# Softmax sum, reciprocal and division of a rotary attention in halves of eight heads, on one Trainium2 chip

## The chip, the cores and the metric

The kernel runs on all eight cores of one Trainium2 chip. Each core has five engines that run side by side, each with its own in-order queue: TensorE (PE, with its weight loads shown as PEld), VectorE (DVE), ScalarE (ACT), GpSimd (POOL) and SyncE (SP, which here only starts transfers). Engines are ordered against each other by semaphores alone. Every core takes 8 of the 64 batches and exchanges nothing with the others. The metric is the device time in microseconds of the slowest core; lower is better.

## The reference, cut to what matters

The model is a small tower: a graph convolution over 75 nodes, then four blocks, each followed by a residual and a layer norm. The change is in the third, a causal attention with rotary positions, 16 query heads of width 64 that share one key and value head, over 64 tokens of a batch:

```
q = x @ wq.T ; kv = x @ wkv.T ; k, v = split(kv)
q = rmsnorm(rope(q)) ; k = rmsnorm(rope(k))
scores = einsum('bqgtd,bqgsd->bqgts', q, k) * scale
scores = where(mask, scores, NEG)
attn = softmax(scores, axis=-1)
out = einsum('bqgts,bqgsd->bqgtd', attn, v)
return out @ wo.T
```

## The kernel before, in words

A core holds 512 tokens. They are worked on as 2 chunks (c = 0, 1) of 256 tokens, and each chunk as 2 blocks of 128 tokens, so there are 4 blocks (n = 0 to 3). A block is two batches of 64 tokens; its score tile is 128 rows by 16 heads by 64 keys, which lies in two PSUM banks of 8 heads each. So nearly all work of the attention is already told apart by block n and half h (heads 0 to 7, heads 8 to 15).

All queues are an order written out by hand, as lists of calls at the end of each engine's program. There is no loop over blocks that sets it, and no planner. A call waits on its semaphores at the head of its engine's queue, so whatever stands behind it waits too.

One block of the attention passes through these steps:

- `scores(n, h)` (PE, L1003 adds the mask, L1007 the products) fills bank h and signals `scores_done`. It waits for `e_ready` of the block before, as the bank is used again, and the first of a chunk waits for `kT_ready` and for all eight `q_sum_ready` of its chunk.
- `scores_max(n, h)` (DVE, L1888), `exp_bias(n, h)` (POOL, L640) and `softmax_exp(n, h)` (ACT, L1446, 8 instructions, one for each head) turn a half into exponentials in `p_sc[:, n % 2]`, and signal `e_ready`.
- `softmax_sum(n)` (DVE): a sum over the keys of all 16 heads (L1898) and a reciprocal (L1901) into `p_inv`, signalling `inv_ready`.
- `softmax_divide(n)` (POOL, L646) multiplies all 16 heads of `p_sc` by `p_inv` and signals `p_ready`.
- `weights_T(n)` (PE, L1019) waits for `p_ready`, then for each half for `vw_ready` (the copies of `copy_values`, as it writes into the same banks), and transposes 4 pairs of heads for each half.
- `copy_pT(n)` (ACT, L1456) copies the two halves to `pT`, and `values_out(n)` (PE, L1030) multiplies them with `vw`, the values already multiplied with the output weights (`values(n, r)`, PE L992, then `copy_values(n)`, DVE L1894).
- `take_out(c)` (DVE, L1905) adds the residual when both blocks of a chunk are done; `rotary_norm` and `moe_norm` (DVE) with `root` (POOL) are the layer norms behind it, and the last block, a mixture of experts, follows.

The queries of a chunk come from a second chain, woven between the first: `queries(c, p)` (PE, L967 and L969) for a pair p of heads into one of two banks, once `q_roped` says that the pair two before it has been read; `square(c, p)` (ACT, L1402); `rope(c, p)` (DVE, L1882), which waits for the square of its own pair and for `rope_add` of the pair two before; `rope_add(c, p)` (POOL, L633); and `query_norms(c, p)` (PE, L982). `keys`, `key_products`, `key_add`, `key_root` and `key_scale` do the same for the key, and `rows_low(c)` (DVE, L1859) readies the tokens for `queries(c, 0)`.

`keep_busy` (PE, L707) is a number of matmuls whose result nobody reads, put between the others. They take their time whether or not anybody waits.

Of the kernel before, what the change touches and what calls it, by code (L numbers as in the profile page):

```python
# [20 lines left out]
ALU = mybir.AluOpType  # L21
ACT = mybir.ActivationFunctionType
AX_X = mybir.AxisListType.X


P = 128
CORES = 8
BATCHES = 64
SEQ = 64
# [21 lines left out]
HEADS = 16  # L51
# [97 lines left out]
def build(nc, t):  # L149

    with ExitStack() as ctx:
        def sb(name, shape, dt=F32):
            return ctx.enter_context(nc.sbuf_tensor(name, shape, dt))

        def sem(name):
            return ctx.enter_context(nc.semaphore(name))
# [148 lines left out]
        p_sum = sb("p_sum", [P, 2, HEADS])  # L305
        p_inv = sb("p_inv", [P, 2, HEADS])
        p_sc = sb("p_sc", [P, 2, HEADS * SEQ])
# [83 lines left out]
        scores_done, max_ready, neg_ready, e_ready = sem("scores_done"), sem("max_ready"), sem("neg_ready"), sem("e_ready")  # L391
        inv_ready, p_ready, pT_done, pT_ready = sem("inv_ready"), sem("p_ready"), sem("pT_done"), sem("pT_ready")
# [17 lines left out]
        mm, go, vec = nc.tensor.matmul, nc.scalar.activation, nc.vector  # L410
# [4 lines left out]
        def blocks_of(ap, width=D):  # L415

            return ap[:, 0:CHUNK_BLOCKS * width].rearrange("p (j d) -> p j d", d=width)
# [12 lines left out]
        def some_heads(half):  # L430

            return slice(half * HEADS // 2, (half + 1) * HEADS // 2)

        y_halves = (slice(0, 2 * ROWS), slice(2 * ROWS, P))
        y_rows = y_ps[:, 0:GROUP_PAIRS * V].rearrange("p (m v) -> p m v", v=V)

# [7 lines left out]
        def wait_if(eng, name, count):  # L444
            if count > 0:
                eng.wait_ge(name, count)
# [26 lines left out]
        def _(pool):  # L473
            order = Chain(pool, pool_order)
            tt = pool.tensor_tensor
# [108 lines left out]
            def root(name, c, eps=EPS_LN):  # L584

                pool.wait_ge(stat_ready[name], c + 1)
                order(pool.tensor_scalar(ln_var[c][:], ln_mv[c][:, :, 1], eps, None, ALU.add))
                order.wait()
                tt(ln_rstd[c][:], ln_var[c][:], half_neg[:, 0:CHUNK_BLOCKS], ALU.pow).then_inc(root_ready[name], 1)
# [27 lines left out]
            def key_add(c):  # L617

                pool.wait_ge(k_read, c + 1)
                order(tt(k_t[:], k_t[:], k_s[:], ALU.add))  # L620
                order.wait()
                pool.sem_inc(k_sum_ready, 1)
                order(tt(k_g[:], k_t[:], over_blocks(qk_gain[:]), ALU.mult))
# [7 lines left out]
            def rope_add(c, p):  # L631
                pool.wait_ge(q_roped, c * PAIRS + p + 1)
                tt(qr[c][:, p], rope_cs[p % 2][:, 0], rope_cs[p % 2][:, 1], ALU.add).then_inc(q_sum_ready, 1)  # L633

            def exp_bias(n, h):

                c, j = divmod(n, CHUNK_BLOCKS)
                pool.wait_ge(q_rms_ready, c + 1)
                pool.wait_ge(max_ready, 2 * n + h + 1)
                tt(p_neg[:, n % 2, some_heads(h)], p_max[:, n % 2, some_heads(h)],  # L640
                   q_neg[c][:, j * HEADS:(j + 1) * HEADS][:, some_heads(h)], ALU.mult).then_inc(neg_ready, 1)

            def softmax_divide(n):
                pool.wait_ge(inv_ready, n + 1)
                probs = p_sc[:, n % 2].rearrange("p (h s) -> p h s", s=SEQ)
                tt(probs, probs, p_inv[:, n % 2].unsqueeze(2).to_broadcast([P, HEADS, SEQ]), ALU.mult).then_inc(p_ready, 1)  # L646

            def gap_power(c):

# [21 lines left out]
            root("lat2", 1)  # L671
            exp_bias(1, 0)
            exp_bias(1, 1)
            softmax_divide(0)
            key_add(1)
            rope_add(1, 0)
            rope_add(1, 1)
# [4 lines left out]
            rope_add(1, 5)  # L682
            rope_add(1, 6)
            rope_add(1, 7)
            softmax_divide(1)
            exp_bias(2, 0)
            exp_bias(2, 1)
            exp_bias(3, 0)
            exp_bias(3, 1)
            softmax_divide(2)  # L690
            root("rot", 0)
            softmax_divide(3)
            root("moe", 0)
            root("rot", 1)
            gap_power(0)
# [6 lines left out]
        def _(pe):  # L702
# [308 lines left out]

            def weights_T(n):

                pe.wait_ge(p_ready, n + 1)
                for half in range(2):
                    pe.wait_ge(vw_ready, min(n + 1, BLOCKS - 1) * 2 + half + 1)
                    for p in range(PAIRS // 2):
                        at = (half * PAIRS // 2 + p) * P
                        ins = nc.tensor.transpose(values_ps[half][:, p * P:(p + 1) * P], p_sc[:, n % 2, at:at + P], ident[:])  # L1019
                    ins.then_inc(pT_done, 1)  # L1020
# [172 lines left out]
            queries(1, 2)  # L1193
            query_norms(1, 1)
            weights_T(0)
            queries(1, 3)
            query_norms(1, 2)
# [12 lines left out]
            scores(2, 0)  # L1210
            scores(2, 1)
            weights_T(1)
            keep_busy(q_ps[0], 4)
            values_out(0)
# [327 lines left out]
        def _(dve):  # L1542
            order = Chain(dve, dve_order)
            tt, stt, ts = vec.tensor_tensor, vec.scalar_tensor_tensor, vec.tensor_scalar
# [76 lines left out]
            def stats(name, c, source=res):  # L1621

                for j in range(CHUNK_BLOCKS):
                    order(vec.bn_stats(ln_stat[c][:, j], source[c][:, j]))
                order.wait()
                for j in range(CHUNK_BLOCKS):
                    ins = vec.bn_aggr(ln_mv[c][:, j], ln_stat[c][:, j])
                ins.then_inc(stat_ready[name], 1)
# [225 lines left out]
            def lattice_norm(c):  # L1854
                normed("lat2", c, lambda j: x_lat[c][:, j])

            def rows_low(c):
                dve.wait_ge(mT_high, c + 1)
                tt(mT_hl[c][D:P], rows_ps[c][D:P, 0:CT], mT_hl[c][D:P].bitcast(F32), ALU.subtract).then_inc(mT_ready, 1)  # L1859
# [16 lines left out]
            def rope(c, p):  # L1876

                n = c * PAIRS + p
                dve.wait_ge(q_sq_ready, n + 1)
                wait_if(dve, q_sum_ready, n - 1)  # L1880
                split = "p s (b t) -> p s b t"
                tt(rope_cs[p % 2][:].rearrange(split, t=SEQ),  # L1882
                   q_ps[p % 2][:].rearrange("p (s n) -> p s n", s=2).rearrange(split, t=SEQ),
                   trig_f[:].unsqueeze(2).to_broadcast([P, 2, CB, SEQ]), ALU.mult).then_inc(q_roped, 1)

            def scores_max(n, h):
                dve.wait_ge(scores_done, 2 * n + h + 1)
                vec.tensor_reduce(p_max[:, n % 2, some_heads(h)], score_ps[h][:].rearrange("p (q s) -> p q s", s=SEQ),  # L1888
                                  AX_X, ALU.max).then_inc(max_ready, 1)

            def copy_values(n):
                for r in range(2):
                    dve.wait_ge(vw_done, 2 * n + r + 1)
                    vec.tensor_copy(vw[:, 2 * n + r], values_ps[r][:]).then_inc(vw_ready, 1)  # L1894

            def softmax_sum(n):
                dve.wait_ge(e_ready, 2 * n + 2)
                order(vec.tensor_reduce(p_sum[:, n % 2], p_sc[:, n % 2].rearrange("p (h s) -> p h s", s=SEQ), AX_X, ALU.add))  # L1898
                order.wait()
                wait_if(dve, p_ready, n - 1)  # L1900
                vec.reciprocal(p_inv[:, n % 2], p_sum[:, n % 2]).then_inc(inv_ready, 1)  # L1901

            def take_out(c):
                dve.wait_ge(o_done, (c + 1) * CHUNK_BLOCKS)
                tt(res[c][:], blocks_of(out_ps), x_lat[c][:, :, 0], ALU.add).then_inc(o_read, 1)  # L1905
                dve.wait_ge(o_read, c + 1)
                stats("rot", c)

            def rotary_norm(c):

                normed("rot", c, lambda j: x_rot[c][:, j])
                dve.wait_ge(norm_ready["rot"], c + 1)
                stats("moe", c, x_rot)
# [121 lines left out]
            fold_biases()  # L2035
            lattice_norm(1)
            scores_max(1, 0)
            rows_low(1)
            softmax_sum(0)
            scores_max(1, 1)  # L2040
            key_products(1)
            rope(1, 0)
# [3 lines left out]
            rope(1, 2)  # L2046
            rope(1, 3)
            rope(1, 4)
            rope(1, 5)
            softmax_sum(1)  # L2050
            rope(1, 6)
            rope(1, 7)
            scores_max(2, 0)
            copy_values(2)
            scores_max(2, 1)
            scores_max(3, 0)
            softmax_sum(2)
            scores_max(3, 1)
            take_out(0)
            copy_values(3)  # L2060
            softmax_sum(3)
            rotary_norm(0)
            moe_norm(0)
            take_out(1)
# [131 lines left out]
```

## Time and profile before

| what | value |
|---|---|
| median of 3 runs | 308.81 us (307.71 to 308.85) |
| the profiled execution's own time | 308.27 us |
| its span on the slowest core (core 4), first to last instruction | 306.5 us |
| spans of the eight cores | 302.7 to 306.5 us |
| PE busy | 292.5 us (95%), 2305 matmuls |
| DVE busy | 223.9 us (73%), 526 instructions |
| ACT busy | 180.5 us (59%), 401 instructions |
| POOL busy | 148.2 us (48%), 216 instructions |
| chain that ended last | PE 77%, DVE 12%, ACT 4%, issue 3%, DMA 2% |

The profiled execution's 308.27 us are its span of 306.5 us and 1.8 us that lie around it. Busy shares are means over the whole span: the first 200 us or so are the graph convolution, and the rotary attention that the change touches fills only about 220 us to 284 us. Its limits are read from there. "issue" is time in which an engine waited for nothing that the profile shows. An idle time's releaser is the event that came last by the profile. Matmul ends are modelled, and some records of single matmuls are missing.

### The profile page before, as it was taken

What the parts mean: (1) busy time and instruction counts of PE and PEld (TensorE: products, weight loads), DVE (VectorE), ACT (ScalarE), POOL (GpSimd) and SP (SyncE); (2) the same over time, 40 slices, a digit from 0 to 9 for tenths busy, and PEclk for the clock granted to TensorE, in tenths of its full rate; (3) what the DMA queues carried; (4) which work ended last, traced back from release to release, by engine and by line L of the source; (5) the groups of instructions that cost most, each with busy time, mean ns of one, the idle gap of its engine ahead of it and who ended that gap; (6) DMA issues with size and microseconds to landing.
All of it is one profiled execution on the core that took longest, in us unless ns stands there. A gap on an engine that the chain in (4) does not pass through costs nothing.

```text
span 306.5 us, 6249 instructions; the slowest of 8 cores (302.7 to 306.5 us)
## 1 busy us (share of the span) xinstructions
PE 292.5 (95%) x2305; PEld 243.8 (80%) x2309; DVE 223.9 (73%) x526; ACT 180.5 (59%) x401; POOL 148.2 (48%) x216
## 2 busy tenths in 40 slices
PE   6899999999999999999999999999899999999992
PEld 4799999999989899798998988447466767678772
DVE  3647597988888888565686787778886378657785
ACT  1476768677766767685768675202132387595450
POOL 3016586767567666546455555011171229515311
PEclk9999999999999999999999999999999599999997
DMA  7980000000000000000000000000000000000000
GB/s 133 301 291 20 4 0 1 2 0 2 0 0 3 0 3 0 0 2 0 2 1 3 0 1 2 0 2 0 2 0 2 2 2 0 2 2 2 0 3 17
DMA packets 4139, 6.21 MB, mean 20 GB/s; under 512 B 1642, under 2 KB 2880, under 8 KB 3854
## 3 DMA queue, kind: packets, MB, share of 16 engines
q1 hardware_dynamic: 3678, 5.24, 6.0%
q10 hardware_dynamic: 432, 0.59, 0.9%
q8 instruction: 18, 0.29, 0.4%
q14 instruction: 11, 0.09, 0.1%
HBM read 5.69 MB, written 0.13 MB: 19 GB/s over the span
## 4 chain that ended last, share of the span: by engine, by line
PE 77%; DVE 12%; ACT 4%; issue 3%; DMA 2%; SPq 0%; POOLq 0%; POOL 0%; DVEq 0%; ACTq 0%
PE bank L736 13%; PE bank L738 12%; PE bank L723 6%; PE bank L752 5%; PE bank L921 5%; PE bank L750 5%; PE bank L749 5%; PE bank L1007 3%; PE bank L992 3%; PE bank L707 2%; PE bank L714 2%; PE bank L913 2%; DMA mix<-in_mix_dram 2%; DVE res L1971 2%; PE bank L967 1%
## 5 line engine op out<-in xcount | busy, mean ns | idle before, releaser
L1592 DVE TENSOR_TENSOR ah_l<-bank,ah_h 128x450 fp32r<-128x450 f32 (+1 forms) x88 | 53.7, 610 | 38.1 <-ACT ah_h L1283 37.0
L518 POOL TENSOR_TENSOR prod<-prod,abar 128x450 f32<-128x450 f32 (+1 forms) x44 | 45.7, 1039 | 67.3 <-ACT prod L1291 67.3
L736 PE MATMUL bank<-mix,h_sb 128*128 128x150 f32 x336 | 71.6, 294 | 0.6 <-ACT h_sb L1276 0.6
L1283 ACT ACTIVATE ah_h<-bank 128x450 fp32r<-128x450 f32 (+1 forms) x88 | 47.0, 534 | 42.0 <-PE bank L738 40.3
L738 PE MATMUL bank<-mix,h_sb 97*128 97x150 f32 x336 | 70.4, 290 | 0.0
L736 PEld LDWEIGHTS bank<-mix,h_sb 128*128 128x128 f32 x336 | 56.9, 189 | 5.6 <-ACT h_sb L1276 0.9
L738 PEld LDWEIGHTS bank<-mix,h_sb 97*128 97x128 f32 x336 | 53.4, 190 | 0.0
L1276 ACT ACTIVATE h_sb<-bank 128x512 f32<-128x512 f32 (+1 forms) x86 | 50.7, 595 | 1.8
L526 POOL TENSOR_TENSOR prod<-prod 128x444 f32<-128x444 f32 x41 | 40.2, 979 | 5.9
L723 PE MATMUL bank<-w_hl,y_hl 128*128 128x512 f32 (+1 forms) x86 | 38.0, 446 | 0.5 <-DVE w_hl L1576 0.5
L749 PE MATMUL bank<-ah_h,w_h 128*128 128x450 f32 (+1 forms) x88 | 36.2, 412 | 0.0
L752 PE MATMUL bank<-ah_l,w_h 128*128 128x450 f32 (+1 forms) x88 | 32.7, 372 | 0.8 <-DVE ah_l L1592 0.8
L750 PE MATMUL bank<-ah_h,w_l 128*128 128x450 f32 (+1 forms) x88 | 32.0, 364 | 0.0
L1603 DVE SCALAR_TENSOR_TENSOR prod<-bank,neg_b,abar 128x450 f32<-128x450 f32 (+1 forms) x44 | 29.2, 663 | 0.2
L1291 ACT ACTIVATE prod<-bank,bn_bias 128x450 f32<-128x450 f32 (+1 forms) x44 | 27.2, 618 | 1.7 <-DVE sT L1616 1.4
L1616 DVE TENSOR_REDUCE sT<-prod 128x12 f32<-128x456 f32 (+2 forms) x44 | 27.3, 621 | 0.0
L707 PE MATMUL bank<-ones 128*128 128x256 bf16 x171 | 24.9, 295 | 1.2 <-POOL ones L479 1.2
L1446 ACT ACTIVATE p_sc<-bank,p_neg,q_rms 128x64 f32<-128x64 f32 x64 | 19.7, 439 | 4.0 <-POOL p_neg L640 3.9
L707 PEld LDWEIGHTS bank<-ones 128*128 128x128 bf16 x171 | 17.4, 105 | 5.4 <-issue 1.4
L752 PEld LDWEIGHTS bank<-ah_l,w_h 128*128 128x128 f32 x88 | 16.5, 188 | 4.1 <-DVE ah_l L1592 2.8
L633 POOL TENSOR_TENSOR qr<-rope_cs 128x256 f32<-128x256 f32 x16 | 11.4, 730 | 14.7 <-DVE rope_cs L1882 14.7
L750 PEld LDWEIGHTS bank<-ah_h,w_l 128*128 128x128 f32 x88 | 16.6, 189 | 1.8
(256 smaller groups left out, 493.0 us busy)
## 6 DMA issues: line engine op xcount, KB each, us to landing
lat_w<-in_lat_w_dram SPq DMA_DIRECT2D x1, 1024.0 KB, 8.5
vw<-in_q_w_dram SPq DMA_DIRECT2D x1, 1024.0 KB, 8.4
rows<-in_rows_dram SPq DMA_DIRECT2D x1, 516.0 KB, 7.6
pT<-in_w_blocks_dram ACTq DMA_DIRECT2D x2, 256.0 KB, 5.1
vw<-in_e_w_dram SPq DMA_DIRECT2D x1, 512.0 KB, 9.3
x_t<-in_x_dram SPq DMA_DIRECT2D x1, 281.2 KB, 7.6
p_sc<-in_mask_dram SPq DMA_DIRECT2D x1, 256.0 KB, 8.6
e_w<-in_e_w_dram SPq DMA_DIRECT2D x1, 256.0 KB, 9.2
```

The source lines that it names most:

```text
L518: ins = tt(nodes, nodes, abar[:].unsqueeze(1).to_broadcast([CH, width // V, V]), ALU.mult)
L526: tt(both[:, :, :, 0:FOLD], both[:, :, :, 0:FOLD], both[:, :, :, V - FOLD:V], ALU.add).then_inc(folded, 1)
L707: mm(ps[:, IDLE_AT:IDLE_AT + 2 * P], ones_bf[:, 0:P], ones_bf, start=start, stop=True, skip_group_check=True)
L723: mm(h0_ps[part][0:rows_n, :], y_hl[:, g % 2, at:at + rows_n], w0_hl[:, (k % 2) * HALF * CH:(k % 2 + 1) * HALF * CH], start=True, stop=Tru ...
L736: mm(ah_ps[pair][:, at:at + 2 * V], h0_sb[:, u % 2, 0, chans], mix[:, 0], start=(q == 0), stop=False, skip_group_check=True)
L738: ins = mm(ah_ps[pair][:, at + V:at + TV], h0_sb[0:REST, u % 2, 1, chans], mix[0:REST, 1], start=False, stop=True, skip_group_check=True)
L749: mm(out, w1_h[:], high, start=True, stop=False)
L750: mm(out, w1_l[:], high, start=False, stop=False)
L752: mm(out, w1_h[:], low, start=False, stop=True).then_inc(z_done, 1)
L1276: go(h0_sb[0:rows_n, u % 2, part, :], h0_ps[part][0:rows_n, :], ACT.Relu).then_inc(h0_ready, 1)
L1283: go(ah_h[:, pair, 0:width], ah_ps[pair][:, 0:width], ACT.Copy).then_inc(ah_high, 1)
L1592: tt(ah_l[:, pair, 0:width], ah_ps[pair][:, 0:width], ah_h[:, pair, 0:width].bitcast(F32), ALU.subtract).then_inc(ah_ready, 1)
```

## The change

Four functions get a half as a second argument or work by halves.

`softmax_sum(n, h)` sums and inverts 8 heads, as soon as `e_ready` counts that half (2n + h + 1, before: both halves). `inv_ready` and `p_ready` now count halves. `softmax_divide(n, h)` divides 8 heads when their reciprocal is there. `weights_T(n)` waits for `p_ready` of each half ahead of the 4 transposes of that half. On POOL the two halves of a division stand where the whole stood. On DVE the second half of a sum stands where the whole stood, and the first half some calls ahead of it: before `rows_low(1)` for block 0, between `rope(1, 4)` and `rope(1, 5)` for block 1, before `scores_max(3, 0)` for block 2, and before `copy_values(3)` for block 3.

```diff
--- before.py
+++ after.py
@@ -431,6 +431,10 @@
 
             return slice(half * HEADS // 2, (half + 1) * HEADS // 2)
 
+        def head_rows(n, half):
+
+            return p_sc[:, n % 2].rearrange("p (h s) -> p h s", s=SEQ)[:, some_heads(half)]
+
         y_halves = (slice(0, 2 * ROWS), slice(2 * ROWS, P))
         y_rows = y_ps[:, 0:GROUP_PAIRS * V].rearrange("p (m v) -> p m v", v=V)
 
@@ -640,10 +644,11 @@
                 tt(p_neg[:, n % 2, some_heads(h)], p_max[:, n % 2, some_heads(h)],
                    q_neg[c][:, j * HEADS:(j + 1) * HEADS][:, some_heads(h)], ALU.mult).then_inc(neg_ready, 1)
 
-            def softmax_divide(n):
-                pool.wait_ge(inv_ready, n + 1)
-                probs = p_sc[:, n % 2].rearrange("p (h s) -> p h s", s=SEQ)
-                tt(probs, probs, p_inv[:, n % 2].unsqueeze(2).to_broadcast([P, HEADS, SEQ]), ALU.mult).then_inc(p_ready, 1)
+            def softmax_divide(n, h):
+                pool.wait_ge(inv_ready, 2 * n + h + 1)
+                probs = head_rows(n, h)
+                tt(probs, probs, p_inv[:, n % 2, some_heads(h)].unsqueeze(2).to_broadcast([P, HEADS // 2, SEQ]),
+                   ALU.mult).then_inc(p_ready, 1)
 
             def gap_power(c):
 
@@ -671,7 +676,8 @@
             root("lat2", 1)
             exp_bias(1, 0)
             exp_bias(1, 1)
-            softmax_divide(0)
+            softmax_divide(0, 0)
+            softmax_divide(0, 1)
             key_add(1)
             rope_add(1, 0)
             rope_add(1, 1)
@@ -682,14 +688,17 @@
             rope_add(1, 5)
             rope_add(1, 6)
             rope_add(1, 7)
-            softmax_divide(1)
+            softmax_divide(1, 0)
+            softmax_divide(1, 1)
             exp_bias(2, 0)
             exp_bias(2, 1)
             exp_bias(3, 0)
             exp_bias(3, 1)
-            softmax_divide(2)
+            softmax_divide(2, 0)
+            softmax_divide(2, 1)
             root("rot", 0)
-            softmax_divide(3)
+            softmax_divide(3, 0)
+            softmax_divide(3, 1)
             root("moe", 0)
             root("rot", 1)
             gap_power(0)
@@ -1011,8 +1020,8 @@
 
             def weights_T(n):
 
-                pe.wait_ge(p_ready, n + 1)
                 for half in range(2):
+                    pe.wait_ge(p_ready, 2 * n + half + 1)
                     pe.wait_ge(vw_ready, min(n + 1, BLOCKS - 1) * 2 + half + 1)
                     for p in range(PAIRS // 2):
                         at = (half * PAIRS // 2 + p) * P
@@ -1893,12 +1902,12 @@
                     dve.wait_ge(vw_done, 2 * n + r + 1)
                     vec.tensor_copy(vw[:, 2 * n + r], values_ps[r][:]).then_inc(vw_ready, 1)
 
-            def softmax_sum(n):
-                dve.wait_ge(e_ready, 2 * n + 2)
-                order(vec.tensor_reduce(p_sum[:, n % 2], p_sc[:, n % 2].rearrange("p (h s) -> p h s", s=SEQ), AX_X, ALU.add))
-                order.wait()
-                wait_if(dve, p_ready, n - 1)
-                vec.reciprocal(p_inv[:, n % 2], p_sum[:, n % 2]).then_inc(inv_ready, 1)
+            def softmax_sum(n, h):
+                dve.wait_ge(e_ready, 2 * n + h + 1)
+                order(vec.tensor_reduce(p_sum[:, n % 2, some_heads(h)], head_rows(n, h), AX_X, ALU.add))
+                order.wait()
+                wait_if(dve, p_ready, 2 * (n - 2) + h + 1)
+                vec.reciprocal(p_inv[:, n % 2, some_heads(h)], p_sum[:, n % 2, some_heads(h)]).then_inc(inv_ready, 1)
 
             def take_out(c):
                 dve.wait_ge(o_done, (c + 1) * CHUNK_BLOCKS)
@@ -2035,8 +2044,9 @@
             fold_biases()
             lattice_norm(1)
             scores_max(1, 0)
+            softmax_sum(0, 0)
             rows_low(1)
-            softmax_sum(0)
+            softmax_sum(0, 1)
             scores_max(1, 1)
             key_products(1)
             rope(1, 0)
@@ -2046,19 +2056,22 @@
             rope(1, 2)
             rope(1, 3)
             rope(1, 4)
+            softmax_sum(1, 0)
             rope(1, 5)
-            softmax_sum(1)
+            softmax_sum(1, 1)
             rope(1, 6)
             rope(1, 7)
             scores_max(2, 0)
             copy_values(2)
             scores_max(2, 1)
+            softmax_sum(2, 0)
             scores_max(3, 0)
-            softmax_sum(2)
+            softmax_sum(2, 1)
             scores_max(3, 1)
             take_out(0)
+            softmax_sum(3, 0)
             copy_values(3)
-            softmax_sum(3)
+            softmax_sum(3, 1)
             rotary_norm(0)
             moe_norm(0)
             take_out(1)
```

## Rows read from the trace of the kernel before

**Rows 1.** Spans and mean granted clock of two of the cores

```profile
core 4: 306.5 us, clock 0.984
...
core 6: 302.7 us, clock 0.998
```

**Rows 2.** Chain of waits, 220 us on, core 4: start, us, what

```profile
263.64 0.40 issue
...
275.70 2.18 PE bank L707 x20
...
283.98 0.30 DVE res L1905
```

**Rows 3.** PE in order of time: start, us, operation, tiles, shapes, count, idle before

```profile
251.14 0.39 PE L967 MATMUL bank<-ah_l,q_wh 128*128 128x256 f32 x1
...
255.11 1.09 PE L1019 MATMUL bank<-ident,p_sc 128*128 128x128 f32 x8
...
260.20 0.38 PE L967 MATMUL bank<-ah_l,q_wh 128*128 128x256 f32 x1
...
260.78 1.03 PE L992 MATMUL bank<-wo_w,v_diag 128*128 128x512 f32 x2
...
261.64 0.38 PE L955 MATMUL bank<-ident,k 128*128 128x128 f32 x2
...
262.52 1.13 PE L992 MATMUL bank<-wo_w,v_diag 128*128 128x512 f32 x2
...
280.88 1.09 PE L1019 MATMUL bank<-ident,p_sc 128*128 128x128 f32 x8
```

**Rows 4.** PE's weight loads in order of time, around 264 us

```profile
263.71 0.10 PEld L1003 LDWEIGHTS bank<-mask_bf,ident_bf 128*128 128x128 bf16 x1 [0.90 <-issue]
```

**Rows 5.** DVE in order of time, 248 to 278 us

```profile
249.56 0.43 DVE L1859 TENSOR_TENSOR ah_l<-bank,ah_l 64x256 fp32r<-64x256 f32 x1 [0.35 <-ACT ah_l L1398]
...
251.56 0.69 DVE L1888 TENSOR_REDUCE p_max<-bank 128x8 f32<-128x512 f32 x1
...
258.77 1.38 DVE L1882 TENSOR_TENSOR rope_cs<-bank,trig_f 128x512 f32<-128x512 f32 x2 [0.88 <-ACT diag L1402]
...
260.07 1.21 DVE L1898 TENSOR_REDUCE p_sum<-p_sc 128x16 f32<-128x1024 f32 x1
...
261.31 0.25 DVE L1901 RECIPROCAL p_inv<-p_sum 128x16 f32<-128x16 f32 x1
...
261.48 1.22 DVE L1882 TENSOR_TENSOR rope_cs<-bank,trig_f 128x512 f32<-128x512 f32 x2
...
277.34 1.22 DVE L1898 TENSOR_REDUCE p_sum<-p_sc 128x16 f32<-128x1024 f32 x1 [0.51 <-ACT p_sc L1446]
```

**Rows 6.** DVE groups, shapes apart: operation, shapes, count, busy us, mean ns

```profile
L1696 DVE RECIPROCAL gate_inv<-gate_sum 128x2 f32<-128x2 f32 x2 | 0.3, 166 | 0.1
```

**Rows 7.** POOL in order of time, 252 to 279 us

```profile
252.55 1.90 POOL L646 TENSOR_TENSOR p_sc<-p_sc,p_inv 128x1024 f32<-128x1024 f32 x1
...
257.93 1.42 POOL L633 TENSOR_TENSOR qr<-rope_cs 128x256 f32<-128x256 f32 x2
...
262.19 1.41 POOL L633 TENSOR_TENSOR qr<-rope_cs 128x256 f32<-128x256 f32 x2 [1.22 <-DVE rope_cs L1882]
...
266.02 0.20 POOL L640 TENSOR_TENSOR p_neg<-p_max,q_neg 128x8 f32<-128x8 f32 x1 [0.57 <-DVE p_max L1888]
...
274.76 1.90 POOL L646 TENSOR_TENSOR p_sc<-p_sc,p_inv 128x1024 f32<-128x1024 f32 x1
...
278.93 1.90 POOL L646 TENSOR_TENSOR p_sc<-p_sc,p_inv 128x1024 f32<-128x1024 f32 x1 [1.28 <-DVE p_inv L1901]
```

**Rows 8.** POOL groups of the whole span, shapes apart

```profile
L526 POOL TENSOR_TENSOR prod<-prod 128x444 f32<-128x444 f32 x41 | 40.2, 979 | 5.9
```

**Rows 9.** Instructions of line 1638 on x_rot: ns min/median/max, first and last start

```profile
L1638 DVE TENSOR_SCALAR x_rot<-res,ln_mv,ln_rstd x4: 223/306/1976, 278.8 to 287.4; 128x64 f32<-128x64 f32 x4
```

**Rows 10.** Busy us in one stretch of core 4, with the granted clock (PEclk)

```profile
238.40:245.20 6.80, 6.33 (x50) 5.22 (x50) 2.32 (x9) 2.65 (x10) 1.14 (x3) 0.50 0.00 1
```

## The prediction

> **What bounds the kernel now.** I looked at the cores first: core 4 ends last and its trace is the one read here; core 6 ends 3.8 us ahead of it, with a mean granted clock of 0.998, where core 4 has 0.984 [rows 1]. Then I read the chain of waits from 220 us on. From there to 283.98 us it lies on PE nearly without a break, and passes to DVE only when `take_out(1)` picks up the last output [rows 2]. So the question for every step is when PE gets to it, and whether PE then waits.
>
> PE seldom waits, because of `keep_busy`. Twenty of these matmuls fill 2.18 us ahead of `weights_T(2)` [rows 2], and they are spent whether the division is done or not. Then I read DVE, POOL and ACT in order of time for 248 to 284 us, and set each `inv_ready` and `p_ready` beside the moment when PE asks for it:
>
> - Block 0: divided from 252.55 to 254.45 [rows 7]. It can't start much earlier, as `exp_bias(1, 1)` stands ahead of it on POOL and waits for the maximum that starts at 251.56 [rows 5]. PE transposes from 255.11 on [rows 3], 0.6 us after it.
> - Block 2: divided from 274.76 to 276.66 [rows 7], 1.2 us before PE is through its twenty fillers (275.70 to 277.88 [rows 2]).
> - Block 3: the sum starts at 277.34, when the last exponentials are there [rows 5]; the division runs from 278.93 to 280.83 [rows 7]; the transposes start at 280.88 [rows 3]. This is the one place where the softmax looks late. But PE has only just come out of `values_out(2)` there, behind ten more fillers, so the two are a tie, not a wait.
>
> The second reading is where PE does wait. `scores(2, 0)` needs all eight `rope_add` of chunk 1. The last two run 262.19 to 263.60 [rows 7], and the mask's weights are loaded at 263.71 [rows 4]; the chain has 0.40 us of "issue" there [rows 2]. How long had PE been free? `values(2, 0)` began at 260.78 and the next matmul at 261.64, so such a pair takes 0.86 [rows 3]. `values(2, 1)` began at 262.52 [rows 3], its first matmul some 0.1 late, so PE was free at about 263.45. Its slack here is about 0.3 us, and the rotary chain on DVE and POOL is the bound.
>
> **The prices.** Half a sum reads 512 elements. Half of the whole, 1.22 [rows 5], is 0.61, the lower bound; the maximum over the same 128x512 takes 0.69, from PSUM [rows 5], the upper bound. I take 0.69, since a fixed part can't be halved. The reciprocal took 0.25 for 16 columns [rows 5] and 0.17 for 2 [rows 6]; for 8 columns I take 0.21 between these. With 0.03 between the two (260.07 plus 1.21, then 261.31) half a `softmax_sum` is 0.93, two are 1.86 against 1.49: 0.37 us more DVE time for a block (0.13 to 0.45 by the bounds).
>
> The Trainium skill ("VectorE: DVE Perf Modes", the section on the TRN2 errata) says that Vector instructions with a source in SBUF pay a fixed latency each, so that many small ones pay it many times: it speaks against this change. With its fixed term of some 150 cycles at 0.96 GHz half a sum is an estimated 0.69 us and a whole 1.22, and the trace's 1.22 agrees; by a plain halving the delay below would be 0.08 smaller.
>
> Half a division has 512 elements. Half of 1.90 [rows 7] is 0.95, the lower bound; 444 elements took 0.98 [rows 8]. The line from there to 1.90 at 1024 gives 1.09 at 512; in proportion 444 elements would give 1.13, the upper bound. I take 1.12, so a pair costs 2.20 with 0.04 of overlap, 0.30 more than now (nothing to 0.35).
>
> **Block 0.** `softmax_sum(0, 0)` now stands ahead of `rows_low(1)`, where DVE idled 0.35 us, from 249.2 [rows 5]. It runs from about there to 250.1; `rows_low(1)` moves from 249.56 to about 250.05 and ends at 250.5. Behind it waits `queries(1, 0)`, which PE starts only at 251.14, behind `scores(1, 1)` [rows 3], so this costs nothing. The other half ends near 251.35, and the maximum moves from 251.56 to about 251.4. POOL gains 0.2 from this and loses 0.3 by the split: `key_add(1)` and the `rope_add`s behind it come about 0.1 us late. `weights_T(0)` has 0.6 to spare.
>
> **Block 1, the term that counts.** The first half of the sum goes between `rope(1, 4)` and `rope(1, 5)`. These two run back to back from 258.77 to 260.15 [rows 5]. `queries(1, 7)` waits for `rope(1, 5)`, since it writes into the bank that this reads, and PE takes it up at 260.20 [rows 3], right when it is released: there is no cover. In the changed kernel `rope(1, 4)` starts 0.14 later, as its `rope_add(1, 2)` (the first of the pair at 257.93 [rows 7]) inherits POOL's delay; then half a sum, of which all but 0.14 of overlap lies ahead of `rope(1, 5)`, adds 0.79. So `rope(1, 5)` and `queries(1, 7)` come 0.92 us late, at about 261.12. Behind `queries(1, 7)` stand `values(2, 0)`, `keys_T(1)`, two `query_norms`, `values(2, 1)` and `scores(2, 0)`, all on PE with no gap between them: PE is free at 263.45 + 0.92 = 264.37.
>
> The other arm: the second half of the sum puts `rope(1, 6)` at 261.83 (now 261.48 [rows 5]), and the last `rope_add` ends at about 263.95, 0.35 late. So the bound changes sides: `scores(2, 0)` used to wait for POOL and now waits for PE's own delayed queue. From mask weights at 263.71, which now load under the matmul before, to a free PE at 264.37, it comes 0.66 us late.
>
> After that everything hangs on it. The maximum, `exp_bias(2, 0)` (at 266.02, after 0.57 of idle [rows 7]), the exponentials, the value copies that `weights_T(1)` waits for, and the PE queue with its fillers all follow `scores(2, 0)`. The split division of block 1 starts 0.35 late and ends 0.65 late, at 266.1, still ahead of the shifted `exp_bias(2, 0)` at 266.7.
>
> **Blocks 2 and 3.** `softmax_divide(2, 0)` stays behind `exp_bias(3, 1)` on POOL, so nothing comes earlier, and the 0.3 it adds lies under the fillers, with 0.9 left. Block 3 does gain: without the shift, half the division could start at 277.95 and all be done at 280.15, not 280.83. But PE comes out of its fillers and `values_out(2)` at 280.9. The gain is at most the 0.05 between 280.83 and 280.88. Ahead of the second half, `copy_values(3)` is pushed back 0.9 us to 277.7, and `weights_T(2)`, which writes into its banks, starts at 277.88, where the fillers end [rows 2]: covered, with 0.2 to spare, and more once PE has shifted. If it weren't, each tenth missing would be a tenth on the end.
>
> **The sum.** 0.66 us on the profiled 308.27 gives 308.9. The profiled execution lies 0.54 below the median of the runs, 308.81; on the median it is 309.5. With the bounds (0.1 for the sum, 0.05 for the reciprocal, 0.3 for POOL below and 0.1 above, 0.1 for the slack, and 0.3 for what the trace doesn't show) it is +0.1 to +1.2, or 308.9 to 310.0.
>
> **Rivals.**
>
> *The last block pays it back.* If the tie at 280.88 hides a real wait, and PE could have gone through the transposes earlier, 0.7 us come back, and the sum is about zero: 308.1 to 308.8. For it: division end and transposes are 0.05 apart. Against it: the fillers before and after are fixed, and `values_out(2)` ends there as well. Or the delay in block 1 is covered by something unseen, with the same result.
>
> *The shared port.* On `x_rot` one of four equal instructions took 1976 ns, not 223 to 306 [rows 9]; it was held until 280.87, and the division on POOL ended at 280.83. If the half reciprocals are held like this, the one of (1, 0) falls under `rope_add(1, 4)` and waits for its end, up to 0.7 more ahead of `rope(1, 5)`: 309.5 plus 0.7, or 310.2. Against it: the sum at 260.07, under a running `rope_add`, took 1.21 and the one at 277.34, with POOL idle, 1.22 [rows 5].
>
> The Trainium skill ("SBUF — State Buffer", the section on the two sides of SBUF) has the same rule: one port pair is shared by VectorE and GpSimd as an exclusive lock for a whole instruction, taken by Vector operations in a two-port mode or with two SBUF inputs. By it the smaller division would free `x_rot` sooner; PE ends later than that norm either way.
>
> *The clock, on the slower side.* PE would now stand still for 0.9 us at 260.2, between query norms of two columns each, so that it does less from 258 to 262 us. On core 4 the granted clock was 0.50 (1.2 GHz) from 238.4 to 245.2 [rows 10], right behind a stretch of one-column matmuls and an idle 0.47 us; core 6 kept 2.4 GHz and ended 3.8 us earlier [rows 1]. If a core that ends late falls to the low level at 260 us, half of the low stretch is lost, 1.7 us for half as long a one and 3.4 for as long: 311.2 to 312.9. It decides if the stall at 260.2 brings the low level on a core that ends late. Against it: PE waits and does query norms in this stretch already, and core 4 kept the full clock there.
>
> **How the numbers follow.** Forecast 0.70 (308.9 to 310.0), paid back or covered 0.13, port 0.07, clock 0.10. The predicted time is 309.5. The range, 308.2 to 311.2, leaves out most of the clock's tenth and the bottom of the first rival. A measurement of this kernel can tell 0.5%, 1.5 us: below 307.3 lies nearly nothing, 0.03; above 310.35 lie the clock and the upper edge of the port, 0.13; the rest, 0.84, is no change that can be told.
>
> **What would show it.** Half sums of 0.69 and half divisions of 1.1 us; `rope(1, 5)` starting some 0.9 later than `rope(1, 4)`'s end, and PE idle for about 0.9 us ahead of `queries(1, 7)`; no idle time before `scores(2, 0)`; `weights_T` never waiting for a half; division of block 3 done well before PE asks. The forecast is wrong if the time from `queries(1, 7)` to `scores(2, 0)` shrinks, if `weights_T(3)` starts earlier counted from `scores(2, 0)`, or if a new stretch at 1.2 GHz appears behind 260 us.

## The result, and the profile after

| | kernel before | changed kernel |
|---|---|---|
| median | 308.25 us (306.76 to 309.81, 20 runs) | 309.30 us (308.39 to 311.65, 20 runs) |
| ratio | | 1.0038, 95% interval 1.0022 to 1.0055 |
| the profiled execution's span, slowest core | 306.5 us (core 4) | 307.1 us (core 5) |
| DVE busy, instructions | 223.9 us, 526 | 224.0 us, 534 |
| POOL busy, instructions | 148.2 us, 216 | 148.5 us, 220 |

The ratio is worth 1.2 us (0.7 to 1.7) on 308.25. It is a small loss, inside the 0.5% that was forecast as "no change", and the predicted 309.5 us lies 0.2 us from the median. That nearness is in part luck. The forecast started from 308.81, the median of 3 runs, which is 0.56 us above that of 20, and added 0.66 us, which is half a microsecond too little and lies just below the interval; the two errors make up for each other. Some executions, of the kernel before too, show cores of a whole die at a low clock and take 19 us or more longer; the ratios and the counts of cores below leave them out. Most of what follows is about the half microsecond that the forecast lacked.

The spans and mean granted clocks of the changed kernel, its last core and its first:

```profile
core 5: 307.1 us, clock 0.982
...
core 2: 303.0 us, clock 0.997
```

DVE in order of time on core 5, around the place where the first half of the sum now stands (start, us, operation, tiles, shapes, count, idle before; these answer to [rows 5]):

```profile
249.23 0.68 DVE L1907 TENSOR_REDUCE p_sum<-p_sc 128x8 f32<-128x512 f32 x1
249.94 0.20 DVE L1910 RECIPROCAL p_inv<-p_sum 128x8 f32<-128x8 f32 x1
250.18 0.43 DVE L1868 TENSOR_TENSOR ah_l<-bank,ah_l 64x256 fp32r<-64x256 f32 x1
...
251.59 0.69 DVE L1897 TENSOR_REDUCE p_max<-bank 128x8 f32<-128x512 f32 x1
...
258.94 0.69 DVE L1891 TENSOR_TENSOR rope_cs<-bank,trig_f 128x512 f32<-128x512 f32 x1 [0.95 <-POOL qr L637]
259.55 0.68 DVE L1907 TENSOR_REDUCE p_sum<-p_sc 128x8 f32<-128x512 f32 x1
260.26 0.20 DVE L1910 RECIPROCAL p_inv<-p_sum 128x8 f32<-128x8 f32 x1
260.38 0.65 DVE L1891 TENSOR_TENSOR rope_cs<-bank,trig_f 128x512 f32<-128x512 f32 x1
260.95 0.68 DVE L1907 TENSOR_REDUCE p_sum<-p_sc 128x8 f32<-128x512 f32 x1
```

Before, the two `rope` calls ran back to back from 258.77 to 260.15. Now 260.38 is the start of the second. PE on the same core (answers to [rows 3] and [rows 4]):

```profile
255.21 1.09 PE L1028 MATMUL bank<-ident,p_sc 128*128 128x128 f32 x8
...
261.09 0.39 PE L976 MATMUL bank<-ah_l,q_wh 128*128 128x256 f32 x1 [0.65 <-DVE rope_cs L1891]
...
261.67 1.02 PE L1001 MATMUL bank<-wo_w,v_diag 128*128 128x512 f32 x2
262.53 0.38 PE L964 MATMUL bank<-ident,k 128*128 128x128 f32 x2
...
263.40 1.12 PE L1001 MATMUL bank<-wo_w,v_diag 128*128 128x512 f32 x2
264.37 0.38 PE L1012 MATMUL bank<-mask_bf,ident_bf 128*128 128x512 bf16 x1
264.68 1.09 PE L1016 MATMUL bank<-k_diag,qr 128*64 128x128 f32 x16
...
281.55 1.09 PE L1028 MATMUL bank<-ident,p_sc 128*128 128x128 f32 x8
```

PE stands still ahead of `queries(1, 7)` (L976 at 261.09) until `rope(1, 5)` is done. From there to the mask of `scores(2, 0)` at 264.37 nothing waits: the 0.40 us of "issue" of [rows 2] are gone, and the bound has changed sides as forecast. Core 5 came 0.10 us late to the start of `weights_T(0)` (255.21, not 255.11), so all further comparison counts from there. In the kernel before the same products began here:

```profile
264.05 1.09 PE L1007 MATMUL bank<-k_diag,qr 128*64 128x128 f32 x16 [0.40 <-POOL qr L633]
```

That is 8.94 us after `weights_T(0)` before and 9.47 after: +0.53. `weights_T(3)` came at 25.77 and comes at 26.34: +0.57. Nothing is gained in block 3.

POOL on the same core (answers to [rows 7]), and the groups of the half operations (ns min/median/max, first and last start):

```profile
252.59 2.05 POOL L650 TENSOR_TENSOR p_sc<-p_sc,p_inv 128x512 f32<-128x512 f32 x2
...
262.51 1.41 POOL L637 TENSOR_TENSOR qr<-rope_cs 128x256 f32<-128x256 f32 x2 [0.66 <-DVE rope_cs L1891]
...
266.65 0.20 POOL L644 TENSOR_TENSOR p_neg<-p_max,q_neg 128x8 f32<-128x8 f32 x1 [0.73 <-DVE p_max L1897]
...
278.44 2.04 POOL L650 TENSOR_TENSOR p_sc<-p_sc,p_inv 128x512 f32<-128x512 f32 x2
```

```profile
L650 POOL TENSOR_TENSOR p_sc<-p_sc,p_inv x8: 1034/1042/1046, 252.6 to 279.4; 128x512 f32<-128x512 f32 x8
...
L1910 DVE RECIPROCAL p_inv<-p_sum x8: 202/203/204, 249.9 to 278.9; 128x8 f32<-128x8 f32 x8
```

The division of block 3 ends at 280.48, and PE asks for it at 281.55: one microsecond of it lies unused.

**Two groups of cores.** I read every core of each profile the same way, from the first transposes of `weights_T(0)` to the first products of `scores(2, 0)` and to `weights_T(3)`. In each kernel the cores fall into two groups (one core of e3, at 8.87, and one of e4, at 10.09, lie between them), and which group a core is in goes with its clock: those at 1.2 GHz for a while around 240 us, long before, are through sooner (A), the rest later (B). In the kernel before, cores 0 and 4 were A and the other six B; the prediction rests on core 4 alone. Its core 5, of group B, needs 9.31 us for what core 4 does in 8.94:

```profile
253.80 1.09 PE L1019 MATMUL bank<-ident,p_sc 128*128 128x128 f32 x8
...
263.11 1.09 PE L1007 MATMUL bank<-k_diag,qr 128*64 128x128 f32 x16
```

The table is worked out from the traces, for cores without a low stretch behind 250 us.

| kernel | to `scores(2, 0)`, A / B | to `weights_T(3)`, A / B | ratio (95%) |
|---|---|---|---|
| before | 8.94 / 9.31 | 25.77 / 26.15 | |
| changed | 9.46 / 9.71 | 26.33 / 26.59 | 1.0038 (1.0022 to 1.0055) |
| e1 | 9.22 / 9.47 | 26.10 / 26.35 | 1.0011 (0.9983 to 1.0039) |
| e2 | 8.75 / 8.98 | 25.62 / 25.85 | 0.9998 (0.9971 to 1.0025) |
| e3 | 8.68 / 9.06 | 25.52 / 25.90 | 0.9980 (0.9953 to 1.0008) |
| e4 | 9.95 / 10.30 | 26.77 / 27.14 | 1.0123 (1.0087 to 1.0159) |
| e5 | 9.44 / 9.71 | 26.32 / 26.59 | 1.0009 (0.9986 to 1.0033) |
| e6 | 9.95 / 10.32 | 26.78 / 27.15 | 1.0043 (1.0022 to 1.0063) |
| e7 | 9.45 / 9.71 | 26.33 / 26.58 | 1.0035 (1.0022 to 1.0048) |
| e8 | 8.93 / 9.28 | 25.77 / 26.11 | 1.0002 (0.9982 to 1.0022) |
| e9 | 9.45 / 9.68 | 25.96 / 26.19 | 1.0041 (1.0021 to 1.0061) |
| e10 | 8.74 / 9.00 | 25.25 / 25.51 | 0.9983 (0.9963 to 1.0003) |
| e11 | 8.68 / 9.03 | 25.52 / 25.86 | 0.9984 (0.9961 to 1.0008) |

So the change costs the chain up to `weights_T(3)` 0.56 us in group A and 0.44 in B. The measured 1.2 us are more than that, and so is the lower end of the interval, 0.7 us.

### The profile page after: what moved, and what is told of

It reads as the page before. It is cut to its first block, busy times and chain, and to the rows that moved or that the text cites. A ratio compares the mean times of both kernels' runs of the same rounds, so it can differ in the third digit from the quotient of the medians.

```text
span 307.1 us, 6271 instructions; the slowest of 8 cores (303.0 to 307.1 us)
## 1 busy us (share of the span) xinstructions
PE 293.4 (96%) x2309; PEld 243.6 (79%) x2309; DVE 224.0 (73%) x534; ACT 180.8 (59%) x401; POOL 148.5 (48%) x220
## 4 chain that ended last, share of the span: by engine, by line
PE 75%; DVE 13%; issue 3%; DMA 2%; ACT 2%; POOL 2%; SPq 0%; POOLq 0%; DVEq 0%; ACTq 0%
PE bank L745 13%; PE bank L747 12%; PE bank L732 6%; PE bank L761 5%; PE bank L930 5%; PE bank L759 5%; PE bank L758 5%; PE bank L716 4%; PE bank L723 2%; DMA mix<-in_mix_dram 2%; PE bank L922 2%; PE bank L1016 2%; PE bank L1001 2%; DVE res L1980 2%; PE bank L1039 1%
## 5 line engine op out<-in xcount | busy, mean ns | idle before, releaser
L716 PE MATMUL bank<-ones 128*128 128x256 bf16 x171 | 26.1, 305 | 1.2 <-POOL ones L483 1.2
L591 POOL TENSOR_SCALAR ln_var<-ln_mv 128x2 f32<-128x2 f32 x12 | 2.6, 220 | 32.1 <-DVE ln_mv L1636 32.0
```

The source lines that it names most:

```text
L716: mm(ps[:, IDLE_AT:IDLE_AT + 2 * P], ones_bf[:, 0:P], ones_bf, start=start, stop=True, skip_group_check=True)
```

## The experiments

**Where the sum of block 1 stands.** Four kernels move it; the first two keep all halves, the others are the kernel before.

```diff
 rope(1, 4)
-softmax_sum(1, 0)
 rope(1, 5)
+softmax_sum(1, 0)
 softmax_sum(1, 1)
```

> The changed kernel, but both halves of the sum of block 1 stand behind rope(1, 5), as the whole did before; all else stays split. Placement theory (the half ahead of rope(1, 5) makes PE stand at queries(1, 7)): PE's wait there goes from 0.65 us back to under 0.15, queries(1, 7) starts within 0.15 us of the end of queries(1, 6); what is left is the split's own 0.3 to 0.35 us on rope(1, 6) and rope(1, 7), so the first products of scores(2, 0) come 0.3 us after those of the kernel before, not 0.55 to 0.65, and the time is 0.3 us above the kernel before (ratio 1.001). Rival, the split itself (more instructions, more waits) costs the time wherever it stands: no change against the changed kernel, ratio 1.003 to 1.004.

Measured: ratio 1.0011. On its core 5 PE gets to `queries(1, 7)` with no wait, and the last `rope_add` is again what `scores(2, 0)` waits for:

```profile
260.36 1.03 PE L1001 MATMUL bank<-wo_w,v_diag 128*128 128x512 f32 x2
...
263.53 0.38 PE L1012 MATMUL bank<-mask_bf,ident_bf 128*128 128x512 bf16 x1 [0.32 <-POOL qr L637]
```

`scores(2, 0)` is 0.28 us later than before in group A (0.16 in B). This is what the split itself costs, by its second reduction and reciprocal. In group A half of the changed kernel's 0.53 comes from the half's place, half from there being two. The time itself can't be told from the kernel before.

```diff
 rope(1, 4)
-softmax_sum(1, 0)
 rope(1, 5)
-softmax_sum(1, 1)
 rope(1, 6)
 rope(1, 7)
+softmax_sum(1, 0)
+softmax_sum(1, 1)
```

> The changed kernel, but both halves of the sum of block 1 stand behind rope(1, 7). Placement theory: neither PE nor the last rope_add waits for a sum; the last rope_add ends at least 0.4 us before PE is free, and scores(2, 0) starts when PE is free, 0.25 to 0.35 us earlier than in the kernel before, counted from the end of weights_T(0). Time 0.3 us below the kernel before (ratio 0.999), though split. Split-itself rival: ratio 1.003 to 1.004, like the changed kernel.

Measured: ratio 0.9998; `scores(2, 0)` 0.19 us (A) or 0.33 us (B) earlier than in the kernel before, though all is split. The direction is as expected, the size only in B (0.25 to 0.35 was expected); the time can't be told from the kernel before.

```diff
 rope(1, 5)
-softmax_sum(1)
 rope(1, 6)
 rope(1, 7)
+softmax_sum(1)
```

> The kernel before, unsplit, with the whole sum of block 1 moved behind rope(1, 7). Placement theory: scores(2, 0) 0.3 to 0.35 us earlier, counted from weights_T(0), time 0.3 us below the kernel before (ratio 0.999); the division of block 1 then ends in the same 0.1 us as the exp_bias(2, 0) behind it could start. Rival (the sum's place does not matter, the changed kernel lost its time elsewhere): no shift at scores(2, 0), ratio 1.000.

Measured: ratio 0.9980, which can't be told from 1, and `scores(2, 0)` 0.26 us (A) or 0.25 us (B) earlier, a little less than the 0.3 expected. No split was needed for that: the sum of block 1 stood in the way of the rotary chain before as well.

```diff
 rope(1, 4)
+softmax_sum(1)
 rope(1, 5)
-softmax_sum(1)
 rope(1, 6)
```

> The kernel before, unsplit, with the whole sum of block 1 between rope(1, 4) and rope(1, 5): the suspected wait in a larger dose without any split. Placement theory: rope(1, 5) 1.35 us later, PE stands 1.3 us at queries(1, 7) less what little it can hide, scores(2, 0) 1.0 to 1.1 us later than in the kernel before, ratio 1.0035; more than the changed kernel. Split-itself rival: nothing, ratio 1.000. Clock rival: such a wait brings a stretch at 1.2 GHz behind 260 us on a core or more, and 1.7 to 3.4 us on the cores that show it; without one the rival falls for waits up to this size.

Measured: ratio 1.0123 in 6 runs, 3.8 us, where the wait alone was expected to give 1.0035. The wait is there with the size expected: on cores that kept their clock `scores(2, 0)` is 1.0 us later. But cores 3, 4, 5 and 7 fell to 1.2 GHz right behind the stall. Core 5, in order of time and then by stretches (us, busy time of PE, PEld, DVE, ACT and POOL, granted clock, DMA share, GB/s):

```profile
261.08 0.39 PE L967 MATMUL bank<-ah_l,q_wh 128*128 128x256 f32 x1 [1.17 <-DVE rope_cs L1882]
...
261.67 1.63 PE L992 MATMUL bank<-wo_w,v_diag 128*128 128x512 f32 x2
```

```profile
256.00:262.00 6.00, 4.55 (x52) 3.66 (x51) 4.49 (x7) 3.25 (x10) 4.43 (x8) 1.00 0.00 0
262.00:268.00 6.00, 6.00 (x33) 3.01 (x33) 0.69 (x1) 1.76 (x6) 3.10 (x3) 0.50 0.01 3
```

The two value matmuls that took 1.03 [rows 3] take 1.63. On this core `scores(2, 0)` begins 12.32 us after `weights_T(0)`, 2.4 later than on the spared cores of its group, and `weights_T(3)` 3.2 later. This is what the slower rival of the prediction said, and here it came with a PE that stands idle for 1.17 us.

**Fillers in the stall.** If the clock is what costs, matmuls that compute nothing but end before PE is released should give the time back.

```diff
 queries(1, 6)
+keep_busy(kv_ps, 7)
 queries(1, 7)
```

> The changed kernel with 7 filler matmuls (0.76 us at the full clock) between queries(1, 6) and queries(1, 7), in the 0.8 to 0.9 us where PE now stands. They end before PE is released, so the order and the first products of scores(2, 0) stay where the changed kernel has them, 0.4 to 0.6 us after the kernel before. Theory A, that part of the measured loss is cores whose clock falls behind this stall: the share of low-clock cores falls back to that of the kernel before, ratio 1.0015 to 1.002. Theory B, the loss is the wait alone: ratio like that of the changed kernel, 1.002 to 1.004, and the same share of cores at a low clock.

Measured: ratio 1.0009, with the chain at the same place as in the changed kernel (9.44 and 9.71). No core of the profile shows a low stretch behind 250 us. The expectation for a clock that is to blame was 1.0015 to 1.002, for the wait alone 1.002 to 1.004; the interval, 0.9986 to 1.0033, holds both in part.

```diff
 rope(1, 4)
+softmax_sum(1)
 rope(1, 5)
-softmax_sum(1)
...
 queries(1, 6)
+keep_busy(kv_ps, 11)
 queries(1, 7)
```

> The kernel before with the whole sum ahead of rope(1, 5), and 11 filler matmuls (1.19 us) in the 1.3 us where PE stands at queries(1, 7). Without fillers this kernel showed low stretches between 252 and 268 us on four of eight cores and ran at 1.0123. Clock theory: no low stretch there on any core, ratio 1.003 to 1.004, which is the wait alone (1.0 us at scores(2, 0)); the fillers give back 2.5 us or more though they compute nothing. Rival (the 3.8 us come from something else in this order): ratio stays near 1.012.

Measured: ratio 1.0043 where it was 1.0123 without the fillers, the intervals far apart, and `scores(2, 0)` at 9.95 and 10.32, as without. Behind 250 us all eight cores kept 2.4 GHz. Core 1:

```profile
259.80 1.38 PE L707 MATMUL bank<-ones 128*128 128x256 bf16 x11
261.76 1.03 PE L992 MATMUL bank<-wo_w,v_diag 128*128 128x512 f32 x2
```

```profile
262.00:268.00 6.00, 5.86 (x61) 3.59 (x60) 2.78 (x5) 2.86 (x10) 3.42 (x4) 1.00 0.01 3
```

So of e4's 3.8 us, 2.5 were the clock and 1.3 the wait, by two ratios that were each taken against the kernel before on the same chip, but on two different chips. The third kernel of this group is the changed one without any edit:

> The changed kernel once more, unaltered, on the same chip as the two above, so that they can be told from it. Ratio 1.002 to 1.0055 by its first measurement; first products of scores(2, 0) 9.4 to 9.7 us after the start of weights_T(0). Clock theory: in its profile at most one or two cores show a low stretch behind 252 us. Wait-alone theory: none.

Measured: ratio 1.0035 in 5 runs. In this profile two of eight cores did fall behind the stall, and one of them, core 1, ended last of all at 308.1 us:

```profile
258.88 0.39 PE L976 MATMUL bank<-ah_l,q_wh 128*128 128x256 f32 x1 [0.66 <-DVE rope_cs L1891]
...
259.55 1.91 PE L1001 MATMUL bank<-wo_w,v_diag 128*128 128x512 f32 x2
```

```profile
256.00:262.00 6.00, 5.08 (x36) 3.04 (x37) 4.09 (x8) 2.18 (x7) 4.49 (x7) 0.78 0.00 0
262.00:268.00 6.00, 6.00 (x52) 3.65 (x51) 1.21 (x3) 1.56 (x6) 1.91 (x3) 0.65 0.01 3
```

On core 1 `weights_T(3)` began 29.76 us after `weights_T(0)`, on core 5 28.17, both of group B, where 26.58 is the rule: such a fall costs its core 1.6 to 3.2 us. The profile of the changed kernel shown further up had none. Every run lists the mean clock of each core; I counted the cores below 0.980, which have lost more clock than most. The count is crude, as a core can lose clock elsewhere too, and one fall alone need not bring it there (cores 1 and 5 of e7's profile, which fell at this stall, have 0.982 and 0.984 and are not in it):

| kernel | cores below 0.980 |
|---|---|
| before, the 82 runs beside e1 to e11 | 20 of 656 |
| changed, e7 and e9 (0.65 us idle at `queries(1, 7)`) | 28 of 296 |
| e1, e2, e3, e10, e11 (no such stall) | 12 of 448 |
| e5 (the stall of the changed kernel, filled) | 4 of 96 |
| e8 (0.91 us idle at `weights_T(3)`) | 3 of 96 |
| e4 (1.17 us idle at `queries(1, 7)`) | 22 of 48 |
| e6 (the stall of e4, filled) | 2 of 88 |

The profiles say it more directly. Between 250 and 290 us no core ran at 1.2 GHz in the nine kernels where PE does not stand idle ahead of `queries(1, 7)` (before, e1, e2, e3, e5, e6, e8, e10 and e11, 72 cores). In the three profiles with 0.65 us of idle PE 5 of 24 cores did, and in e4's 4 of 8.

The slowest of eight cores sets the time, so one fall on any core that is late already is enough.

**Block 3 and its fillers.** The half division lies ready before PE asks. These kernels take ten of the twenty fillers ahead of `weights_T(2)` away.

```diff
-keep_busy(q_ps[0], 20)
+keep_busy(q_ps[0], 10)
 weights_T(2)
```

> The kernel before with 10 instead of 20 filler matmuls ahead of weights_T(2). My theory of block 3: behind the fillers the end of the undivided division (280.83) is a second bound 0.05 us away. So weights_T(2) starts about 1.0 us earlier, PE then waits 0.9 to 1.0 us for the whole division of block 3, and weights_T(3) starts at the same time, 25.77 or 26.15 us after weights_T(0), within 0.1. Ratio 1.000, or up to 1.003 if the new wait lets a clock fall. Rival (PE's fillers alone were the bound): weights_T(3) 1.0 us earlier, ratio 0.9965.

Measured: ratio 1.0002, `weights_T(2)` 1.0 us earlier, `weights_T(3)` at 25.77, to the hundredth where it was. PE now waits for the undivided division. Core 1, waits (waiting, releaser: us in total, times, longest):

```profile
PE bank L1019 <- POOL p_sc L646: 0.9, 1, 0.9
```

> The changed kernel with 10 instead of 20 filler matmuls ahead of weights_T(2). My theory: the halves now pay, since the division of block 3 ends 1 us before PE asks; the next bound is copy_values(3), pushed back by the first half of the sum, which holds the second half of weights_T(2). weights_T(3) 0.4 to 0.5 us earlier than in the changed kernel (25.9 or 26.15 instead of 26.33 or 26.59 after weights_T(0)), ratio 1.001 to 1.002 on the kernel before, as the loss at queries(1, 7) stays. Rival (block 3 has nothing to give): no change at weights_T(3), ratio 1.0035.

Measured: `weights_T(3)` at 25.96 and 26.19, 0.37 to 0.40 us earlier than in the changed kernel. The next bound is the value copy, as expected. Core 5:

```profile
PE bank L1028 <- DVE vw L1903: 0.4, 1, 0.4
```

The time did not follow: 1.0041, not the 1.001 to 1.002 expected. Three of eight cores of its profile fell behind 256 us at the stall of `queries(1, 7)`, which this kernel keeps, and 11 of its 96 cores were below 0.980. The gain is in the chain; that the clock covers it in the time fits these counts but isn't shown, as no run fills the stall of this kernel.

The last two put the sum of block 1 behind `rope(1, 7)` and take ten fillers away, with halves (e10) and whole (e11).

> The changed kernel with the sum of block 1 behind rope(1, 7) and 10 fillers ahead of weights_T(2): both findings together. weights_T(3) 25.2 us after weights_T(0) on most cores, 0.5 to 0.6 before the kernel before; ratio 0.998.

> The kernel before, unsplit, with the sum of block 1 behind rope(1, 7) and 10 fillers ahead of weights_T(2). The whole division of block 3 bounds: weights_T(3) 25.5 us after weights_T(0), as with 20 fillers, ratio 0.999. If e10 is ahead of this one at weights_T(3) by 0.3 us, that is what the halves are worth in block 3.

Measured: e10 0.9983 with `weights_T(3)` at 25.25 and 25.51, e11 0.9984 with 25.52 and 25.86. In the chain the halves are ahead by 0.27 to 0.35 us, and counted from `scores(2, 0)` by 0.33 in both groups, which is what they are worth in block 3 once nothing hides it. In the time the two can't be told apart. Both medians (307.60 and 307.85 us, beside 308.28 for the kernel before on that chip) are lower than those of the kernel before and the changed one. Their intervals end at 1.0003 and 1.0008, so both beat the changed kernel but not, for certain, the one before.

## Why the prediction was right or wrong, point by point

- **The bound.** Right. PE does not wait for any `p_ready`, and e8 shows the second bound right behind it, as the 0.05 us between 280.83 and 280.88 said: with a microsecond of fillers gone the end of `weights_T(3)` doesn't move.
- **Half prices.** The half sum took 0.68 (forecast 0.69) and the reciprocal 0.20 (0.21). The half division took 1.04, not 1.12, and a pair 2.05, not 2.20. The Trainium skill ("VectorE: DVE Perf Modes", the section on the TRN2 errata) gives each Vector instruction with a source in SBUF a fixed cost; the trace agrees: half a sum takes 0.68 and a whole 1.22, so two halves take 0.14 us more.
- **Block 0.** `rows_low(1)` and the start of the queries as forecast. The maximum came 0.07 earlier (251.59 less the 0.10 of this core, against 251.56 [rows 5]), not 0.2, so POOL gained less than I gave it. With the cheaper division the two errors cancel in part: the `rope_add` pair is 0.07 late, not 0.14.
- **`queries(1, 7)`.** It came 5.09 us after `weights_T(0)` and comes at 5.88: 0.79 late, forecast 0.92, the missing 0.13 being the two errors above and a reciprocal that overlaps more. The idle time that the profile shows there is 0.65 us, where the forecast had 0.9. `scores(2, 0)` 0.53 late, forecast 0.66. The mechanism and the change of sides are as forecast, and e1, e3 and e4 show that it is the sum's place; e1 adds that the split alone costs half of it, by the rotary chain.
- **One core stood for eight.** Six of the eight cores were in group B, whose chain loses 0.40 to 0.44. The row read was from the slowest core, and that was a core whose clock had been low at 240 us. The forecast is too high there.
- **The clock, the term put at nothing.** This is the step that failed. I made it a case of its own with a chance of 0.10, all or nothing, and left it out of the sum, with the argument that "core 4 kept the full clock there". But it isn't one case or the other. At this stall 5 of 24 profiled cores fell (in e7 and e9), where none of 72 did without it, and 28 of 296 cores end below 0.980, where with the old order 20 of 656 do. The sign of being wrong, a new stretch at 1.2 GHz behind 260 us, is absent from the first profile and present in those of e7 and e9. Core 4 was also a poor core to judge by: it had been low at 240 us, and all five that fell had not.

  How much of the time this is can only be estimated. Of the changed kernel's 20 runs, 8 hold a core below 0.980, and of the 82 of the kernel before, 18. The others have medians of 308.90 us (12 runs) and 308.27 us (64 runs), 0.6 us apart, which is about the chain's share and the forecast's 0.66; the rest of the 1.2 us lies in the runs with such a core. This sorts the runs by what happened in them, so it shows where the excess lies and not what brings it. Filling the stall takes the ratio from 1.0038 and 1.0035 to 1.0009, the same way, but the intervals overlap (0.9986 to 1.0033 against 1.0022 to 1.0055 and 1.0022 to 1.0048). So for the changed kernel the price of the clock is likely and not shown; shown it is for the longer stall, by e4 against e6.
- **The payback rival.** It fell: nothing came back in block 3 (3.16 us from `weights_T(2)` to `weights_T(3)` before, 3.14 after, and 16.83 from `scores(2, 0)` to `weights_T(3)` before, 16.87 after).
- **The port rival.** It fell for the reciprocals: all eight took 202 to 204 ns, the one at 260.26 under a running `rope_add` too. `x_rot`, held 1976 ns [rows 9], is held 1080 now:

```profile
L1647 DVE TENSOR_SCALAR x_rot<-res,ln_mv,ln_rstd x4: 307/398/1080, 279.1 to 288.1; 128x64 f32<-128x64 f32 x4
```

It ends when the second half of the division does (280.5). By the rule of the Trainium skill ("SBUF — State Buffer", the two sides of SBUF) a hold lasts as long as the instruction on the other engine. The trace agrees: 1976 ns beside a division of 1.90 us, 1080 beside one of 1.04. Nobody waited for that norm.

## What to carry to other kernels

Before splitting a step so that its first half is ready sooner, ask who would take it sooner; here PE was still busy with its own matmuls and fillers whenever a half came ready, and the first half was put ahead of the one instruction that PE was waiting for. A wait of PE had two prices here: its length on the chain, and the chance that the clock falls behind it, on any of eight cores; judge the second by how often it happens over many runs and cores, not by one profile. If a wait of PE can't be avoided, try fillers inside it that end before the release: in e5 and e6 they cost the chain nothing, and in e6 they gave the second price back.

## What the runs showed that was not expected

- How little it takes: 1.17 us of idle PE, near query norms of two columns, brought 1.2 GHz on 4 of 8 cores, and 0.65 us on 5 of 24 (none in the first profile, two in e7, three in e9). With 0.65 us it fell only on cores that had kept 2.4 GHz at 240 us, on 5 of 10 of them, and on none of the 14 that had been low there; with 1.17 us and more it fell on two of four of each kind. Why isn't known. In e8 PE idled 0.91 us between fillers and 64-column and 128-column matmuls, and no core of its profile fell there. So the length of the wait alone does not tell.
- Eleven matmuls whose results nobody reads took e4's ratio from 1.0123 to 1.0043, some 2.5 us.
- A core that has lost clock around 240 us does the 9 us to `scores(2, 0)` faster than the others, by 0.37 us in the kernel before and 0.25 in the changed one. Which wait ahead of `weights_T(0)` sets this I haven't tried; it stays open.
